# Output stage of a gated-delta kernel: later slots for a turn's last pair

**Profiler page.** How to read it: one execution, slowest core, us unless ns; L and a number is a source line. 1 busy time by engine, 2 the same in 40 slices (tenths; PEclk the granted TensorE clock), 3 DMA queues, 4 the chain that set the end, 5 groups by cost and what they waited for, 6 DMA issues and landing times. The chain is left out here.

```text
span 1367.1 us, 36016 instructions; the slowest of 8 cores (1354.1 to 1367.1 us)
## 1 busy us (share of the span) xinstructions
PE 1155.8 (85%) x15646; PEld 899.3 (66%) x15646; DVE 806.7 (59%) x1801; ACT 568.7 (42%) x1130; POOL 237.4 (17%) x122
## 2 busy tenths in 40 slices
PE   2998857999999748899897899978999789865786
PEld 1443346888888647786776777867768677553685
DVE  5587476454644465467564665746757567542564
ACT  2535045333322145445453355543455434423752
POOL 3213034041300050002200013000040000101641
PEclk9999979999999957899997999979999999976898
DMA  9500012020200050000100021000210002001520
GB/s 265 186 0 1 0 64 92 31 77 17 69 25 0 1 136 1 3 3 3 34 3 1 3 95 33 3 2 3 95 33 3 3 2 95 3 1 46 173 93 16
DMA packets 27693, 58.63 MB, mean 43 GB/s; under 512 B 2320, under 2 KB 7696, under 8 KB 26512
## 3 DMA queue, kind: packets, MB, share of 16 engines
q1 hardware_dynamic: 27536, 56.33, 13.0%
HBM read 55.80 MB, written 0.52 MB: 41 GB/s over the span
## 5 line engine op out<-in xcount | busy, mean ns | idle before, releaser
L954 PE MATMUL banks<-f_x_hi,f_w_hi 128*128 128x512 f32 (+1 forms) x384 | 141.5, 368 | 26.0 <-ACT f_silu L821 17.9
L2004 PE MATMUL banks<-b_x_hi,b_w_hi 128*128 128x256 f32 (+1 forms) x448 | 157.3, 351 | 4.9 <-ACT b_raw L1340 3.6
L1687 DVE SCALAR_TENSOR_TENSOR b_conv<-b_raw,b_taps,b_conv 128x256 f32<-128x256 f32 x312 | 136.1, 479 | 18.1 <-ACT b_conv L1347 15.1
L954 PE MATMUL banks<-f_x_lo,f_w_hi 128*128 128x512 f32 (+1 forms) x384 | 140.0, 365 | 0.0
L954 PE MATMUL banks<-f_x_hi,f_w_lo 128*128 128x512 f32 (+1 forms) x384 | 140.0, 364 | 0.0
L2004 PE MATMUL banks<-b_x_lo,b_w_hi 128*128 128x256 f32 (+1 forms) x448 | 130.2, 291 | 0.0
L2004 PE MATMUL banks<-b_x_hi,b_w_lo 128*128 128x256 f32 (+1 forms) x448 | 129.9, 290 | 0.0
L1401 ACT COPY b_small_X<-banks 128x256 f32<-128x256 f32 x80 | 29.8, 373 | 186.1 <-PE banks L2086 114.2
L2004 PEld LDWEIGHTS banks<-b_x_hi,b_w_hi 128*128 128x128 f32 x448 | 90.0, 201 | 24.8 <-ACT b_raw L1340 9.9
L890 DVE TENSOR_TENSOR f_h<-banks,f_silu 128x512 f32<-128x512 f32 (+1 forms) x48 | 28.6, 601 | 131.0 <-PE banks L954 107.8
L768 POOL TENSOR_TENSOR f_w_lo<-stage,f_w_hi 128x2048 fp32r<-128x2048 f32 x15 | 78.5, 5235 | 144.0 <-ACT f_w_hi L792 144.0
(11 more groups left out here) (282 smaller groups left out, 2538.0 us busy)
## 6 DMA issues: line engine op xcount, KB each, us to landing
stage<-in_b_qkvz SPq DMA_DIRECT2D x8, 1024.0 KB, 8.8
stage<-in_ffn_gate SPq DMA_DIRECT2D x6, 1024.0 KB, 5.3
stage<-in_ffn_up SPq DMA_DIRECT2D x6, 1024.0 KB, 5.0
stage<-in_ffn_down SPq DMA_DIRECT2D x6, 1024.0 KB, 5.0
b_w_z<-in_b_qkvz SPq DMA_DIRECT2D x8, 512.0 KB, 5.2
b_o_cur<-in_b_out SPq DMA_DIRECT2D x4, 1024.0 KB, 6.2
a_w_in<-in_a_in SPq DMA_DIRECT2D x4, 768.0 KB, 14.3
a_gate<-in_x SPq DMA_DIRECT2D x2, 1024.0 KB, 10.0
```

The lines of the kernel that those rows point to most:

```text
L954: mm = pe.matmul(bank, w[:, j % SLOTS, kind, cols], x[:, k, t, :], start=(k == 0 and i == 0), stop=(k == KD - 1 and i == 2))
L1687: dve.scalar_tensor_tensor(conv[:, i, b, :], raw[:, i, b, tap:tap + 2 * P], taps[:, HEADS * (q // PAIRS) + b, i, tap:tap + 1], conv[:, i, ...
L2004: mm = pe.matmul(flat(bank[i % 2])[:, 2 * P * b + new.start:2 * P * b + new.stop], wt[:, k, b, i * P:(i + 1) * P], xt[:, k, at + new.start ...
```

**Starting point.**

| | us |
|---|---|
| time, median of 3 runs | 1370.71 (1364.39 to 1372.03) |
| profiled execution, its own time | 1368.87 |
| span of its slowest core | 1367.1 (cores: 1354.1 to 1367.1) |
| TensorE matmul busy | 1155.8 (85%) |
| TensorE weight load busy | 899.3 (66%) |
| VectorE busy | 806.7 (59%) |
| ScalarE busy | 568.7 (42%) |
| GpSimd busy | 237.4 (17%) |

**Computes.**

```python
x = x + attn_a(layernorm(x))        # layer A
x = x + ffn(layernorm(x))
x = x + attn_b(layernorm(x))        # layer B, below
x = x + ffn(layernorm(x))

# attn_b: 8 key heads, 16 value heads, 128 x 128 state for each value head
q, k, v = split(silu(causal_conv4(qkv)))       # projections of x, z besides
def step(S, (qt, kt, vt, gt, bt)):             # one token after another
    S = S * exp(gt)
    delta = (vt - kt @ S) * bt
    S = S + outer(kt, delta)
    return S, (qt * 128 ** -0.5) @ S
o = scan(step, 0, ...)
xf = o * silu(z)
xn = xf * rsqrt(mean(xf * xf, -1) + 1e-6) * norm_weight
return xn @ w_out.T
```

**Modification.** All four engines' `step` functions are reordered; no instruction is added or taken away. ScalarE: the squares of flight 0 stand before the copy of flight 1's state product, those of flight 1 (of the pair before) behind the copy of level 2; the copies of the transposed output stand behind level 4 (flight 1) and level 5 (flight 0). VectorE: the scalings and the small products of the means stand one to two joins later, and `add_up` of flight 0 moves into the following iteration. TensorE: the four `project_out` products of flight 0 move from the levels of their own iteration to the following iteration, around the transposes of the values and ahead of `pick`; `within_chunk` of flight 1 comes behind level 1's first half, its transpose from level 2 to level 4, its four products from levels 3 and 4 to level 5, two at a time. Behind the last iteration the products and the addition of flight 0 are now done in front of flight 1's.

```diff
--- before.py
+++ after.py
@@ -1475,20 +1475,19 @@
                         copy_raw(V, c)
                     else:
                         first_tap(V, c)
+                if out:
+                    mean_square(0, i)
+                    from_state(1, i)
+                if inverts:
+                    level(n, 2)
                 if out_before:
                     mean_square(1, i - 1)
-                if out:
-                    from_state(1, i)
-                if inverts:
-                    level(n, 2)
                 if comes:
                     if turn_begins:
                         first_tap(V, c)
                     else:
                         copy_raw(V + 1, c)
                         first_tap(V + 1, c)
-                if out:
-                    mean_square(0, i)
                 if inverts:
                     level(n, 3)
                 if turn_begins:
@@ -1497,8 +1496,6 @@
                 if over:
                     high_weights(c // PAIRS + 1, 0)
                     high_weights(c // PAIRS + 1, 1)
-                if out_before:
-                    output_T(1, i - 1)
                 if inverts:
                     level(n, 4)
                 if over:
@@ -1506,13 +1503,16 @@
                     high_weights(c // PAIRS + 1, 3)
                 if inverts:
                     diagonal(n)
+                if out_before:
+                    output_T(1, i - 1)
                 if out:
-                    output_T(0, i)
                     solved(1, i)
                 if comes and not turn_begins:
                     silu_qkv(c)
                 if inverts:
                     level(n, 5)
+                if out:
+                    output_T(0, i)
                 if comes and turn_begins:
                     silu_qkv(c)
                 if z_comes:
@@ -1898,14 +1898,12 @@
                 if runs:
                     new_state(0, i)
                 if out_before:
-                    gated(1, i - 1)
+                    add_up(0, i - 1)
                 convolutions(0)
                 if inverts:
                     join(n, 1)
                 if out:
                     gated(0, i)
-                if out_before:
-                    mean_square(1, i - 1)
                 if c + 1 < STEPS and is_full(c + 1):
                     halo(Q, c + 1)
                 convolutions(1)
@@ -1913,28 +1911,30 @@
                     join(n, 2)
                     if is_full(n):
                         within_chunk(n)
+                if out_before:
+                    gated(1, i - 1)
+                convolutions(2)
+                if inverts:
+                    join(n, 3)
                 if out:
                     mean_square(0, i)
                 if out_before:
-                    normalised(1, i - 1)
-                convolutions(2)
-                if inverts:
-                    join(n, 3)
+                    mean_square(1, i - 1)
                 if runs:
                     right_side(1, i)
                 convolutions(3)
+                if inverts:
+                    join(n, 4)
+                    upper_half(n)
                 if out:
                     normalised(0, i)
-                if inverts:
-                    join(n, 4)
-                    upper_half(n)
+                if out_before:
+                    normalised(1, i - 1)
                 if runs:
                     to_the_end(1, i)
                 convolutions(4)
                 if inverts:
                     off_diagonal(n)
-                if out_before:
-                    add_up(1, i - 1)
                 convolutions(5)
                 if comes:
                     log_decays(0, c)
@@ -1944,8 +1944,8 @@
                     last_join(1, n)
                 if runs:
                     new_state(1, i)
-                if out:
-                    add_up(0, i)
+                if out_before:
+                    add_up(1, i - 1)
                 if comes:
                     key_scales(c)
 
@@ -1961,6 +1961,7 @@
             key_scales(0)
             for i in range(-1, STEPS):
                 step(i)
+            add_up(0, STEPS - 1)
             gated(1, STEPS - 1)
             mean_square(1, STEPS - 1)
             normalised(1, STEPS - 1)
@@ -2231,16 +2232,21 @@
                 beside()
                 if runs:
                     solve(0, i)
+                if out_before:
+                    project_out(0, i - 1, 0)
+                    project_out(0, i - 1, 1)
                 if inverts:
                     value_tokens(0, n)
                 beside()
                 if inverts:
                     value_tokens(1, n)
+                if out_before:
+                    project_out(0, i - 1, 2)
+                    project_out(0, i - 1, 3)
+                if inverts:
                     pick(n)
                 if runs:
                     to_state(0, i)
-                if out_before:
-                    within_chunk(1, i - 1)
                 if inverts:
                     level_x(n, 0)
                 beside()
@@ -2253,6 +2259,8 @@
                 beside()
                 if inverts:
                     level_x(n, 1)
+                if out_before:
+                    within_chunk(1, i - 1)
                 beside()
                 if inverts:
                     level_y(n, 1)
@@ -2264,48 +2272,38 @@
                 beside()
                 if inverts:
                     level_y(n, 2)
+                beside()
+                if inverts:
+                    level_x(n, 3)
+                beside()
+                if inverts:
+                    level_y(n, 3)
+                if runs:
+                    solve(1, i)
+                beside()
+                if inverts:
+                    level_x(n, 4)
+                beside()
+                if inverts:
+                    level_y(n, 4)
                 if out_before:
                     output_T(1, i - 1)
                 beside()
                 if inverts:
-                    level_x(n, 3)
+                    level_x(n, 5)
                 if out_before:
                     project_out(1, i - 1, 0)
-                beside()
-                if inverts:
-                    level_y(n, 3)
-                if out_before:
                     project_out(1, i - 1, 1)
                 if runs:
-                    solve(1, i)
+                    to_state(1, i)
                 if out:
                     output_T(0, i)
                 beside()
                 if inverts:
-                    level_x(n, 4)
+                    level_y(n, 5)
                 if out_before:
                     project_out(1, i - 1, 2)
-                if out:
-                    project_out(0, i, 0)
-                beside()
-                if inverts:
-                    level_y(n, 4)
-                if out_before:
                     project_out(1, i - 1, 3)
-                if out:
-                    project_out(0, i, 1)
-                beside()
-                if inverts:
-                    level_x(n, 5)
-                if out:
-                    project_out(0, i, 2)
-                if runs:
-                    to_state(1, i)
-                beside()
-                if inverts:
-                    level_y(n, 5)
-                if out:
-                    project_out(0, i, 3)
                 beside()
                 while parts:
                     parts.pop(0)()
@@ -2331,6 +2329,8 @@
             key_tokens(0)
             for i in range(-1, STEPS):
                 step(i)
+            for u in range(U):
+                project_out(0, STEPS - 1, u)
             within_chunk(1, STEPS - 1)
             output_T(1, STEPS - 1)
             for u in range(U):
```

More of the change, by code:

```diff
@@ L1925, in step @@
                 convolutions(3)
-                if out:
-                    normalised(0, i)
                 if inverts:
@@ L1930, in step @@
                     upper_half(n)
+                if out:
+                    normalised(0, i)
+                if out_before:
+                    normalised(1, i - 1)
                 if runs:
@@ L2284, in step @@
                 if inverts:
-                    level_x(n, 4)
+                    level_y(n, 5)
                 if out_before:
                     project_out(1, i - 1, 2)
-                if out:
-                    project_out(0, i, 0)
-                beside()
-                if inverts:
-                    level_y(n, 4)
-                if out_before:
-                    project_out(1, i - 1, 3)
-                if out:
-                    project_out(0, i, 1)
-                beside()
-                if inverts:
-                    level_x(n, 5)
-                if out:
-                    project_out(0, i, 2)
-                if runs:
-                    to_state(1, i)
-                beside()
-                if inverts:
-                    level_y(n, 5)
-                if out:
```

(2 more changed lines are left out.)

**Effect.** Faster: a run takes 1.6% less time than it did.

The changed kernel takes 1350.1 us (median of 4 runs, 1347.15 to 1353.13) against 1371.37 us (4 runs) for the kernel before; the ratio is 0.9844, 95% interval 0.981 to 0.9878. Measured once more on another chip it was 0.9867 (0.9829 to 0.9904). The profiled execution has spans of 1335.6 to 1346.5 us over the cores, against 1354.1 to 1367.1 before. Some executions run slower on one die of the chip; the times are medians over all runs and the ratios compare the other runs alone, so the two need not divide exactly.

The account below looks back on a forecast made before the run. TensorE was taken to bound the delta layer, with some 7 us idle in each output iteration. From 1370.7 us, 19 off for idle time (10 joins, 9 copies), 7 back and 4 off for clock gave about 1355 us, range 1343 to 1368.

Parts of the forecast that it names:

- The main cause: Output iterations: VectorE's 5.47 us wait for flight 0's squares delays a join, TensorE waits 4.08 us; removal likely 10 us, at most 12.
- The waits for the copy: TensorE's waits for the copy of the transposed output before its first product: 9 us of 13.4 us would go.
- The give-back: New waits from deferred products, addition and scaling of flight 0 cost 6 us; products behind the last iteration cost 1 us.
- The crowded start of the following iteration: Flight 0's products and addition move there and would bring new waits, part of the 6 us given back.
- The 1 us for the products at the end: Flight 0's products now done behind the last iteration would add 1 us.
- The clock: TensorE's granted clock in the output stretches would recover from 0.87 to near 1.00 over parts of three, giving about 4 us.

**Why the prediction was right, and where its terms missed.**

**The main cause.** In each of three output iterations VectorE stood 5.5 us for the squares of flight 0 with a join behind them in its queue, and TensorE stood 4.1 us for that join. Moving nothing but the squares, ahead of a state copy on ScalarE, took the join's waits from 26.9 to 14.5 us and the time from 1370.3 to 1350.3 us, as low as the whole change (1350.1 us). Moving only their reader behind the join, with the squares as late as ever, took the time to 1355.2 us. Putting both back into the changed kernel brought it to 1364.9 us. The prediction had named this wait, its length and its number; its cause was right.

VectorE runs its queue in order, and the trace shows it: the reader stood 5.47 us for the squares, and the convolutions and the join behind it ran only after it. By the Trainium skill, page "Perfetto Trace Analysis", section "Tensor Engine Instruction (MATMUL, LD_WEIGHTS)", the execution queues of ScalarE, VectorE and GpSimd are strictly first in, first out, and the trace agrees.

**Its size: mis-sized.** The prediction put the removal of this wait at 10 us, with 12 at most. Alone it gave 20 us with the squares early and 15 with the reader late: 13.1 and 10.0 us of idle time, and besides them matmuls that ran at the higher clock (TensorE's busy time, span less idle, fell from 1150.3 us to 1143.4 and 1144.4). And the prediction did not see that the change also takes away a second wait of this kind: in the iterations behind the output ones VectorE stood 3.2 us for the squares of flight 1 ahead of a join, and TensorE 2.4 to 2.6 us for the join. In the full change the joins' wait fell from 26.9 to 5.7 us, by 21.2.

**The waits for the copy: removed, but worth nothing on top.** The prediction took 9 us off for products that no longer follow their copy. The wait fell further than that, from 13.4 to 1.6 us. But the kernel that has only the early squares keeps all of those 13.4 us, and the wait for the squares of flight 1 besides, and is as fast as the changed one. The two intervals for the ratios (0.9823 to 0.9903 and 0.981 to 0.9878) leave room for some 7 us either way. With the squares of flight 0 and their reader left at their old places, all the other parts together gave 4 to 5 us.

**The give-back: right in kind, half its size.** The prediction gave back 6 us for new waits, since the scaling now stands before VectorE's work for the last level, and 1 us for the products behind the last iteration. The two waits above fell by 33.0 us together, and TensorE's idle time by 18.6, so some 14 us came back. Most of it is one wait: TensorE's for VectorE's copies of the off-diagonal blocks, in front of level 5, rose from 3.0 to 11.9 us. The crowded start of the following iteration, which was to share the price, cost next to nothing: the wait for VectorE's matrices there is 4.5 us, 4.2 before. The 1 us for the products at the end did not appear; the last stretch differs by 0.1 us.

**The clock: the step that failed.** The prediction took off 4 us because the granted clock would recover in the output stretches. In the changed kernel it did not. The three output iterations stand at 0.84, 0.92 and 0.92 on core 1, against 0.81, 0.93 and 0.93 on the same core before; over the eight cores the lower level costs 2.2 us less in these three stretches in one profiled execution and 0.8 us more in another, and TensorE's busy time is as before (1150.5 us). With one call moved alone, on either engine, it did come: the lower level costs 9.0 us less in the same stretches with the squares early and 9.2 us less with the reader late. By the Trainium skill, page "TensorE: Matmul & The Clock Gate", section "What's actually happening", the lower clock is the resting state and activity lifts it. The trace of before fits that: on core 5 the lower level begins at 720.9 us, inside the wait of 4.1 us that ends at 722.0 us. In the changed kernel idle time does not account for it: it has less idle time than the kernel with early squares and the lower clock for longer. And with two convolution taps put behind the off-diagonal copies, so that the wait of 1.9 us fell to 0.7 (1.0 us of it came back in the wait behind), no clock came back; in that kernel it fell on one core with TensorE busy for 12.5 of the 13.2 us before. What brings it there stays open.

So the sum of 1355 us came within 5 us of 1350.1 partly by luck, because the misses cancelled. In its terms the prediction had 10 us off for the joins' wait, 9 off for the copy waits, 7 back and 4 off for the clock; by TensorE's waits and idle time the full change had about 21 off, 12 off, 14 back and nothing for the clock.

**What to carry to other kernels.**

When an engine with an ordered queue waits for a side result in front of work that the critical engine needs, either produce the side result earlier or read it later; one moved call gave the full gain here on the one side (20 us) and most of it on the other (15 us). Before a large reordering is kept, try its parts alone, since the waits it removes elsewhere can be worth nothing. Count idle time and clock apart: the same matmuls cost 40.3 or 44.3 us in an output iteration.

**What the runs showed of the hardware.**

The lower clock did not follow the idle time from kernel to kernel. With the early squares alone TensorE had 5.5 us more idle time than with the full change, yet lost 104.0 us to the lower level over the span against 109.0 and 115.6 us in two executions of the full change. It also came without a wait: with the two taps moved, on one core, TensorE was busy for 12.5 of 13.2 us at the full clock, no wait was longer than 0.7 us, and the clock was at 0.50 in the 13.5 us behind. The same program, on two chips, differs by 6.6 us in this loss from one profiled execution to another, more than the 4 to 5 us that all parts but the main one gave, and a single execution cannot size an effect of the clock.
